# A graph attention kernel: ScalarE's order of work in the attention steps, and residuals by pairs of units

### Which function is being tuned?

```python
def gatv2_layer(x, Wl, bl, Wr, br, att, bias, src, dst, n):
    xl = (x @ Wl + bl).reshape(n, H, C)          # H = 8, C = 32
    xr = (x @ Wr + br).reshape(n, H, C)
    e = leaky_relu(xl[src] + xr[dst], 0.2)
    logits = einsum('ehc,hc->eh', e, att)
    m = segment_max(logits, dst)
    p = exp(logits - m[dst])
    denom = segment_sum(p, dst)
    alpha = p / (denom[dst] + 1e-16)
    out = segment_sum(xl[src] * alpha[:, :, None], dst)
    return out.mean(axis=1) + bias

h1 = gatv2_layer(x, Wl[0], ...)
x = batchnorm_train(leaky_relu(h1, 0.01) + x, ...)   # three such layers; the last has no leaky_relu
```

### Which lines change?

In each attention step ScalarE does `keep` of step s+3 first, then the one-hot and the weights of step s+1, then `linear` of step s; before, `keep` came last. The residuals of two units are done by three operations over both instead of three for each, after both outputs are there; for this the bias is stored twice side by side (`cb2`).

```diff
             def act_body(l, g, i, a, b, ends_group, ends_b=None):
                 k0 = (g * BODIES + i) * S6
                 for s in range(S6):
+                    if a and (s + 3 < S6 or not ends_group):
+                        keep(l, g, i, k0 + s + 3, s + 3)
                     if b and (s + 1 < S6 or not (ends_group if ends_b is None else ends_b)):
                         weights_of(l, g - 1, i, s + 1)
                     if a:
                         linear(l, k0 + s, s % 2, (g * BODIES + i) * 2 + s // J, s // J, s % J)
-                    if a and (s + 3 < S6 or not ends_group):
-                        keep(l, g, i, k0 + s + 3, s + 3)
...
-            op.scalar_tensor_tensor(cb[:], hsum[:, 0:LAYERS, :], 1.0 / H, cb[:], ALU.mult, ALU.add)
+            for b in range(2):
+                op.scalar_tensor_tensor(cb2[:, :, b * C:(b + 1) * C], hsum[:, 0:LAYERS, :], 1.0 / H, cb[:], ALU.mult, ALU.add)
...
-            def residual(l, m, r):
-
-                v.wait_ge(o_done, AHEAD + l * SELF + m + 1)
-                here = hn[:, blocks(m), :]
-                seq(op.scalar_tensor_tensor(here, psum[:, 4 + r, 0:2 * C].rearrange("p (b c) -> p b c", b=2), 1.0 / H,
-                                            cb[:, bass.ds(l, 1), :].to_broadcast([P, 2, C]), ALU.mult, ALU.add))
+            def residuals(l, i):
+
+                v.wait_ge(o_done, AHEAD + l * SELF + i * 2 + 2)
+                here = hn[:, bass.ds(i * 4, 4), :] if not isinstance(i, int) else hn[:, i * 4:i * 4 + 4, :]
+                rows = xn[:, bass.ds(i * 4, 4), :] if not isinstance(i, int) else xn[:, i * 4:i * 4 + 4, :]
+                seq(op.scalar_tensor_tensor(here.rearrange("p (r b) c -> p r (b c)", r=2), psum[:, 4:6, 0:2 * C], 1.0 / H,
+                                            cb2[:, bass.ds(l, 1), :].to_broadcast([P, 2, 2 * C]), ALU.mult, ALU.add))
                 seq(op.scalar_tensor_tensor(here, here, slope[:, bass.ds(l, 1)], here, ALU.mult, ALU.max))
-                op.tensor_tensor(here, here, xn[:, blocks(m), :], ALU.add).then_inc(h_done, 1)
+                op.tensor_tensor(here, here, rows, ALU.add).then_inc(h_done, 2)
...
                     for r in range(2):
                         normalized(l, i * 2 + r + 2, r)
-                        residual(l, i * 2 + r, r)
-                residual(l, SELF - 2, 0)
-                residual(l, SELF - 1, 1)
+                    residuals(l, i)
+                residuals(l, SELF // 2 - 1)
```

More of the change, by code:

```diff
@@ L127, in gatv2_program @@
         cb = sb("cb", [P, LAYERS, C])
+        cb2 = sb("cb2", [P, LAYERS, 2 * C])
         gm = sb("gm", [P, LAYERS, C])
```

### What did one profiled run look like?

One profiled execution on the slowest core, in us unless ns is written; L12 is line 12 of the kernel. 1 busy time (PEld: TensorE's weight loads), 2 busy tenths in 40 slices (PEclk: granted clock), 3 DMA queues, 4 the chain that ended last, 5 costly groups with the idle time before them and its releaser, 6 DMA issues.

```text
span 7818.0 us, 174125 instructions
## 1 busy us (share of the span) xinstructions
PE 6224.6 (80%) x26044; PEld 4669.8 (60%) x26045; DVE 6308.9 (81%) x12352; ACT 3323.2 (43%) x10977; POOL 5105.3 (65%) x8694
## 2 busy tenths in 40 slices
PE   0588888887668888888756888888875799999998
PEld 0365555555536555555544555556554688888887
DVE  7577878887758778888775878778877899999999
ACT  0144444445214444444521444444452344444444
POOL 1777777774177777777317777777731566666665
PEclk8789989999678999888967989998896555555555
DMA  2111111111011111111101111111110111111111
GB/s 88 46 32 31 32 31 32 34 29 19 6 31 32 31 31 32 31 35 29 17 7 31 31 31 32 31 32 34 30 16 13 35 32 31 32 32 31 32 32 29
DMA packets 214546, 237.88 MB, mean 30 GB/s; under 512 B 72925, under 2 KB 195902, under 8 KB 213950
## 3 DMA queue, kind: packets, MB, share of 16 engines
q1 hardware_dynamic: 93630, 163.53, 6.6%
q0 software_dynamic: 120704, 72.40, 6.0%
HBM read 222.44 MB, written 13.20 MB: 30 GB/s over the span
## 4 chain that ended last, share of the span: by engine, by line
PE 37%; DVE 21%; issue 19%; DVEq 12%; another core or an unknown queue 4%; ACT 3%; POOL 2%; DMA 1%; ACTq 1%; POOLq 0%; SPq 0%
PE psum L646 12%; PE psum L661 11%; PE psum L648 4%; DVE xs L1541 3%; PE psum L634 3%; DVEq L1213 2%; DVE u L1179 2%; DVEq L1526 2%; PE psum L637 2%; DVE acc L1553 2%; PE psum L792 1%; DVE acc L1220 1%; DVEq L1010 1%; POOL xg L500 1%
## 5 line engine op out<-in xcount | busy, mean ns | idle before, releaser
L500 POOL DMA_INDIRECT xg<-table,idx x2808 | 2871.9, 1023 | 1108.0 <-PE psum L637 458.3
L646 PE MATMUL psum<-wz,xt 128*128 x5928 | 1967.6, 426 | 343.0 <-ACT lin L858 194.1
L661 PE MATMUL psum<-px,oh 128*128 128x272 f32 x5616 | 1696.0, 427 | 144.3 <-DVE acc L1220 77.0
L646 PEld LDWEIGHTS psum<-wz,xt 128*128 128x128 f32 x5928 | 1054.9, 208 | 819.0 <-issue 395.3
L840 ACT ACTIVATE dist<-iota_f,ndloc 128x128 f32<-128x128 f32 x2808 | 974.2, 394 | 1179.5 <-PE psum L661 633.2
L661 PEld LDWEIGHTS psum<-px,oh 128*128 128x128 f32 x5616 | 1010.9, 200 | 485.0 <-DVE acc L1220 177.8
L546 POOL DMA_INDIRECT xg<-table,idx x936 | 911.8, 974 | 501.9 <-issue 290.1
L1187 DVE TENSOR_REDUCE lr<-u 128x16 f32<-128x512 f32 x1482 | 1012.5, 685 | 196.2 <-DVE u L1179 89.1
L792 PE MATMUL psum<-w2e,xt 65*128 65x256 f32 x1872 | 1056.6, 668 | 133.2 <-DVE xs L1541 66.8
L1206 DVE TENSOR_TENSOR px<-xs,pg 128x528 f32 (+1 forms) x1404 | 993.2, 708 | 194.0 <-issue 120.6
L1179 DVE SCALAR_TENSOR_TENSOR u<-psum,atts 128x512 f32<-128x512 f32 x1482 | 1015.3, 685 | 98.1 <-PE psum L648 77.3
(11 more groups left out here) (270 smaller groups left out, 7606.8 us busy)
## 6 DMA issues: line engine op xcount, KB each, us to landing
dr<-dlocs SPq DMA_DIRECT2D x468, 192.0 KB
xg<-table,idx POOLq DMA_INDIRECT x3744
at<-w_rows SPq DMA_DIRECT2D x156, 192.0 KB
fl<-flags SPq DMA_DIRECT2D x30, 576.2 KB
flags<-fl SPq DMA_DIRECT2D x10, 576.2 KB, 3.1
table<-xn SPq DMA_DIRECT2D x3, 784.0 KB, 3.7
xp<-keys SPq DMA_DIRECT2D x5, 385.0 KB, 4.5
u<-keys SPq DMA_DIRECT2D x5, 385.0 KB, 4.5
```

The source lines that it names most:

```text
L500: nc.gpsimd.indirect_dma_start(out=xg[:, s % S6, t, 96:128], out_offset=None, in_=table, in_offset=bass.IndirectOffsetOnAxis(ap=idx[:, s, ...
L646: pe.matmul(out_z, xt[:, r, e * P:(e + 1) * P], wz[:, bass.ds(l, 1), :].rearrange("p o z -> p (o z)"), start=True, stop=False)
L661: last = pe.matmul(agg_ps(r), oh[:, r, e, :], px[:, r, e, :], start=(e == 0), stop=(e == 1))
```

### What were the times without the change?

| what | value |
|---|---|
| time, median of 3 runs | 7824.67 us (7809.24 to 7830.75) |
| the profiled execution: its own time, its span | 7819.9 us, 7818.0 us |
| TensorE busy | 6224.6 us (80%) |
| VectorE busy | 6308.9 us (81%) |
| ScalarE busy | 3323.2 us (43%) |
| GpSimd busy | 5105.3 us (65%) |
| mean granted TensorE clock | 0.778 of full speed |

### What happened to the run time?

Change in run time: +2.3%.

| what | before | after |
|---|---|---|
| time, median of 8 runs each | 7823.21 us (7809.24 to 7833.85) | 8004.32 us (7984.60 to 8010.24) |
| ratio, 95% interval | | 1.0229 (1.0218 to 1.0241) |
| span of the profiled execution | 7818.0 us | 8013.5 us |

What follows compares the result with a forecast made beforehand. The prediction took the attention loops' bound to change from step to step, TensorE back to back in fast ones, a new chain after the reorder. Sum: 7825 + 340 - 60 - 20 = 8085 us, range 7790 to 8380.

Steps and rivals of the forecast that it cites:

- fast steps: Attention loops: where everything is ahead, TensorE runs back to back, successive front transposes 2.37 us apart; elsewhere 3 us and more.
- a third of the steps are fast: Attention loops: estimated share of the 1,260 steps running front and aggregation together that TensorE now does in 2.37 us.
- a chain of 3.19 us over one step: Attention loops: ScalarE's whole step between one projection and the next, 0.15 + 1.43 + 0.27 + 1.34, at least 3.19 us at full clock.
- 340 us are lost: Attention loops: 1,260/3 steps lose 0.82 us each, as 3.19 us replaces 2.37.
- about 60 us come back: Attention loops: time returned where a front waited for a late copy, about 60 us.
- nothing is lost at the lower clock: Attention loops at the lower clock: TensorE's own step is longer than the chain, so no loss there.
- the sum: Whole kernel: 7825 + 340 - 60 - 20 = 8085 us.
- the residuals save some 20 us: Residual stage: pairs halve VectorE's small operations, but TensorE is busy 67.96 of 82.00 us and both outputs must be ready.
- The other side of the forecast: Attention loops: fast steps rare, 118.6 us of transposes' waits vanish, residuals give 25 us: 7680 us; chance of faster 0.19.

### Why was the prediction right in the main cause, and what it mis-sized?

The main cause of the 2.3% (7823.2 to 8004.3 us) is a wait at the head of ScalarE's step: the copy of the front's rows for step s+3 has to wait until the projection of step s+1 has released the buffer it overwrites, and everything that ScalarE does after it in that step, the one-hot and the small copy (`linear`) that releases the next projection, waits along. The new order by itself, with the residuals as they were, is slower by a ratio of 1.0213; a third buffer, which lets the copy wait for one projection earlier, brings the same order to 0.9989, while in the old order it is worth 0.0013 only.

The lengths of steps below are the distances between starts of the small copy in the trace, over the 1,233 steps inside the groups in which front and aggregation overlap, unless another mark is named.

- That fast steps are bound by TensorE at 2.37 us, and that a third of the steps are fast: right. By the last matmul of each projection, 368 of 1,179 steps away from group ends took 2.34 to 2.41 us before, and none after. By the small copy's starts half of the steps, 632, took less than 2.9 us.
- That the new order closes a chain of 3.19 us over one step, from the projection's end over the copy, the one-hot and the small copy to the next projection: right. The steps after repeat at 3.14 us, and the terms were read from single rows: 1.43 us from copy to small copy as forecast, 0.31 for 0.27, 1.37 for 1.34, 0.03 for 0.15.
- That 340 us are lost, 420 fast steps at 0.82 us each: 353 us by the small copy's starts (steps fell short of 3.14 us by 453 us in sum before, by 100 us after). That this is so close is in part luck. The steps under 2.9 us became fewer by 552 (632 to 80), which is 0.64 us for each, so more steps lost less each; and by the last matmuls of the projections 436 us are lost.
- That about 60 us come back where a front waited for a late copy: this is the step that failed. 198 us came back (steps exceeded 3.14 us by 510 us in sum before, 312 us after; by the projections 273 us), and that wait does not account for it. TensorE's idle time ahead of the front's transposes did fall, from 348.5 to 170.5 us; but with a third buffer in the old order, on another chip, it was 169.6 us too, with 622.8 us ahead of the projections (343.0 before), and the kernel took 7917.9 us for the 7928.7 of the kernel before there, a ratio of 0.9987. Sorted by the granted clock, 104 of the 198 us lie in steps wholly at the higher level of 2.4 GHz (335 to 231 us above 3.14 us) and 94 in steps with some time at the lower one, of which there were 232 before and 64 after. Steps of 3.5 to 4 us, some 73 in a layer before, were only 4 to 9 in a layer after. What shortened the long steps at the higher level stays open.
- That nothing is lost at the lower clock, because TensorE's own step is longer there than the chain: it holds in the stretch of the kernel after that is shown here, at 0.50 of full speed. Its projections start 4.82 us apart, and TensorE does not stand still ahead of the second one: the small copy had ended 0.62 us before it. Such steps are few; 40 of the 1,233 lie wholly at the lower level before and 11 after.

```profile
2617.70:2624.50 6.80, 5.88 (x16) 4.22 (x17) 4.29 (x8) 2.40 (x10) 4.67 (x8) 0.50 0.03 7
```

```profile
2618.62 1.25 PE L647 MATMUL psum<-wz,xt 128*128 x2 [3.40 <-ACT lin L859]
...
2622.66 0.16 ACT L859 COPY lin<-psum 128x16 f32<-128x16 f32 x1
...
2623.44 1.09 PE L647 MATMUL psum<-wz,xt 128*128 x2
```

- Group ends were not in the sum: the steps across them took 591 us for 552.
- That the residuals save some 20 us: 9 us by the traces, and by times nothing that can be measured: with the residuals by pairs alone, on another chip, the kernel took 7927.1 us for the 7928.9 of the kernel before there. The reason given held: TensorE has 64 of 75 us to do in that stage at half its clock, and now stands still for 0.74 us in each pair until the residuals are done, from the timeline after:

```profile
2135.76 0.29 DVE L1366 TENSOR_TENSOR hn<-hn,xn  x1
2136.19 1.91 PE L737 MATMUL psum<-wn,at 128*128 x8 [0.74 <-DVE hn L1366]
```

So 8085 us was forecast and 8004.3 measured, within a wide range of 7790 to 8380. Direction and mechanism are as forecast. In terms of the sum, 340 - 60 - 20 = 260 us were forecast, and the traces give 353 - 198 + 39 - 9 = 185 us, where the medians differ by 181: what long steps gave back is the term that was most out. The other side of the forecast, that the 118.6 us in which the transposes waited for the copy would be gained, failed although that wait went: the time was lost again ahead of the projections, where TensorE's idle time rose from 343.0 to 875.7 us.

The Trainium skill, PSUM — Partial Sum Buffer, Engine vs sequencer instructions, calls ScalarE's queue strictly first in, first out. This case's trace agrees: as the copy moved ahead of the one-hot, its idle time went from 1001.7 to 2837.1 us and that of the one-hot from 1179.5 to 84.5 us; nothing passed the waiting copy. The Trainium skill, Perfetto Trace Analysis, Optimization Strategy, says that a gap which repeats unchanged on the engine that should be full can mean too few buffers for the next tile. Here gaps of 0.38 to 0.40 us repeated ahead of TensorE's projections while a buffer was short by one, and with the third buffer the time came back (1.0213 to 0.9989).

### What carries over to other kernels?

Before an instruction is moved forward on an in-order engine, ask what it waits for and what stands behind it: if a later engine waits for what stands behind it, and the wait is for that same engine, the two run in turn; one more buffer takes that wait away, though here it only brought the time back to that of the old order (0.9989, and 0.9987 with the old order and the third buffer). A wait that goes is not yet time that is gained: here the one ahead of the transposes went, and TensorE waited ahead of the projections instead. What a reorder costs can be worked out before it is made: close each loop of waits over one step, add its terms from rows, and compare with the shortest step of today, not with the mean. The mean hides both ends: long steps have room to give back, and here they gave back over half of what the short ones lost (198 of 353 us).

### What did the runs show of the hardware that was not expected?

In a fixed place of the body of six steps, 122 of 210 steps took 4.0 to 4.6 us after the change, where the others mostly took 3.1 to 3.2. Before it one place stood out too, with 3.96 us on average where the others had 2.90 to 3.22. In the rows below the copy of the front's rows starts 1.25 us after the projection it waits for has ended (2664.02 to 2665.27), and VectorE stands still for 1.06 us just before, with no releaser that the profile shows. What holds them both stays open.

```profile
2663.74 0.28 PE L649 MATMUL psum<-bz,ones_b 96*128 x1
...
2664.74 0.76 DVE L1208 TENSOR_TENSOR px<-xs,pg 128x528 f32 x1 [1.06 <-issue]
2665.27 0.37 ACT L852 COPY xt<-psum 128x256 f32<-128x256 f32 x1 [2.70 <-PE psum L649]
```

Before the change the residual's second and third operation took up to 903 and 843 ns, for 283 and 224 ns at best, where GpSimd's product (line 534) ran beside them; after it they take at most 352 and 293 ns, but VectorE's sum of the products takes 1.31 us beside GpSimd's product, and 0.69 us alone:

```profile
2131.06 0.69 DVE L1356 TENSOR_TENSOR gb<-gb,xp 128x512 f32<-128x512 f32 x1
...
2132.03 1.23 POOL L535 TENSOR_TENSOR xp<-xn,gate 128x512 f32 x1 [3.14 <-DVE gb L1356]
2132.50 1.31 DVE L1356 TENSOR_TENSOR gb<-gb,xp 128x512 f32<-128x512 f32 x1
```

The collision did not vanish, it moved to a larger operation, which was stretched 9 of 78 times before and 42 of 78 after. In sum over these three operations, what they took beyond their shortest fell from 44.9 to 26.5 us. The residual's first operation, which reads PSUM, stayed within 214 to 225 ns before. The Trainium skill, SBUF — State Buffer, Who interferes with whom, says that a VectorE instruction with two inputs in SBUF and a GpSimd instruction that reads SBUF exclude each other; these durations agree, though no run here takes GpSimd's product away.
